# A new global order of the steps of four batches, with 50 dummy matmuls in place of 100

## The diff under test

Only the string SCHEDULE changes. It lists the same real steps in another order and W0.w0 to W0.w49 in place of W0.w0 to W0.w99. The diff is cut to the stage of A2 (first hunk), the stretch from B1.nht to the first scores of B1 (second), that of B2 (third) and that of B3 (fourth).

```diff
-A0.x1 A2.proj A1.ov1 A2.gf A1.og A2.kt A2.pt0 W0.w50 W0.w51 W0.w52 W0.w53 W0.w54 A2.pt1 W0.w55 A1.ot A2.gp A1.pr
-A2.y0 W0.w56 W0.w57 W0.w58 W0.w59 W0.w60 W0.w61 W0.w62 W0.w63 W0.w64 A2.y1 A1.x1 A2.pt2 B0.x1c W0.w65 W0.w66 W0.w67
-W0.w68 W0.w69 W0.w70 W0.w71 W0.w72 W0.w73 W0.w74 A2.pt3 W0.w75 W0.w76 B0.nht B0.pqk A2.dv A2.yt0 A2.yt1 A2.kty0
-A2.kty1 A2.kty2 A2.ht0 A2.ht1 W0.w77 W0.w78 W0.w79 W0.w80 W0.w81 W0.w82 W0.w83 A2.ht2 A2.ok0 W0.w84 A2.ok1
-A2.softmax0 A2.softmax1 W0.w85 W0.w86 W0.w87 W0.w88 W0.w89 W0.w90 A2.qet0 W0.w91 W0.w92 B0.sc0 B0.sc1 B0.sc2 W0.w93
+A1.qet1 A1.r1 A1.r2 A1.r3 A1.ov0 A0.ot A0.pr A0.x1 A2.proj A1.ov1 A2.gf A1.og A2.kt A2.pt0 W0.w25 A2.pt1 W0.w26 A1.ot
+A2.gp A1.pr A2.y0 A1.x1 B0.x1c A2.y1 A2.pt2 B0.nht A2.pt3 B0.pqk A2.dv A2.yt0 A2.yt1 A2.kty0 A2.kty1 W0.w27 A2.kty2
+A2.ht0 A2.ht1 B0.sc0 B0.sc1 W0.w28 W0.w29 A2.ht2 W0.w30 B0.sc2 W0.w31 A2.ok0 A2.ok1 W0.w32 B0.sc3 B0.sc4 W0.w33
...
-A3.pt0 B0.lg A3.pt1 A3.gp B0.gate B0.gt B1.x1c A3.y0 A3.y1 A3.pt2 M0.up0 M0.up1 B1.nht A3.pt3 B1.pqk A3.dv A3.yt0
-A3.yt1 M0.up2 M0.gelu0 A3.kty0 A3.kty1 A3.kty2 M0.up3 M0.up4 A3.ht0 A3.ht1 A3.ht2 B1.sc0 B1.sc1 B1.sc2 A3.ok0
+A3.y0 A3.y1 W0.w49 M0.up0 M0.up1 A3.pt2 M0.up2 B1.nht A3.pt3 B1.pqk A3.dv A3.yt0 A3.yt1 M0.gelu0 A3.kty0 A3.kty1
+A3.kty2 A3.ht0 B1.sc0 B1.sc1 B1.sc2 B1.sc3 A3.ht1 A3.ht2 M0.up3 B1.sc4 M0.up4 A3.ok0 B1.sc5 B1.sc6 B1.sc7 A3.ok1
...
-M0.down10 B1.gt B2.x1c M0.down11 M0.down12 B2.nht B3.x1c M0.down13 B2.pqk M0.down14 M0.down15 B3.nht M0.end0 M0.end1
-M1.up0 M1.up1 M1.up2 M1.gelu0 B2.sc0 B2.sc1 B2.sc2 B2.sc3 M1.up3 B2.sc4 B2.sc5 M1.up4 B2.sc6 M1.gelu1 M1.up5 M1.up6
+B3.x1c M0.down13 B2.pqk M0.down14 M0.down15 B3.nht M0.end0 M0.end1 M1.up0 B2.sc0 M1.up1 M1.up2 B2.sc1 M1.gelu0 M1.up3
+M1.up4 B2.sc2 M1.gelu1 M1.up5 M1.up6 M1.up7 B2.sc3 B2.sc4 B2.sc5 M1.up8 B2.sc6 B2.sc7 B2.sc8 B2.sc9 B2.sc10 M1.up9
...
-M1.gelu5 M1.up13 B3.pqk B2.s0 B2.s1 M1.up14 M1.up15 B2.s2 B2.s3 B2.s4 B2.av0 B2.s5 B2.s6 M1.gelu6 M1.b2 M1.down0
-M1.gelu7 B2.s7 M1.down1 M1.down2 M1.down3 B3.sc0 B3.sc1 M1.down4 B3.sc2 B3.sc3 M1.down5 B3.sc4 B3.sc5 B3.sc6 B2.s8
+B2.sc11 M1.gelu2 M1.up10 M1.up11 M1.gelu3 M1.gelu4 B2.mt M1.up12 M1.gelu5 B3.pqk B2.s0 M1.up13 M1.up14 B2.s1 B2.s2
+B2.s3 B2.s4 B2.av0 B2.s5 B2.s6 M1.up15 B2.s7 M1.gelu6 B3.sc0 B3.sc1 M1.b2 M1.down0 B3.sc2 B3.sc3 B2.s8 B3.sc4 B3.sc5
```

More of the change, by code:

```diff
@@ L63 @@
 SCHEDULE = """
[L64 to L68, removed]
@@ L69 @@
-A1.kty1 A0.qet0 A0.r0 A0.qet1 A1.kty2 A0.r1 A0.r2 A1.ht0 A1.ht1 A0.r3 A0.ov0 A1.ht2 A1.ok0 A1.ok1 A1.softmax0
-A1.softmax1 A0.ov1 A0.og A1.qet0 A1.r0 A1.qet1 A1.r1 A1.r2 A1.r3 A1.ov0 A0.ot W0.w46 W0.w47 W0.w48 W0.w49 A0.pr
-A0.x1 A2.proj A1.ov1 A2.gf A1.og A2.kt A2.pt0 W0.w50 W0.w51 W0.w52 W0.w53 W0.w54 A2.pt1 W0.w55 A1.ot A2.gp A1.pr
-A2.y0 W0.w56 W0.w57 W0.w58 W0.w59 W0.w60 W0.w61 W0.w62 W0.w63 W0.w64 A2.y1 A1.x1 A2.pt2 B0.x1c W0.w65 W0.w66 W0.w67
-W0.w68 W0.w69 W0.w70 W0.w71 W0.w72 W0.w73 W0.w74 A2.pt3 W0.w75 W0.w76 B0.nht B0.pqk A2.dv A2.yt0 A2.yt1 A2.kty0
@@ L74 @@
-A2.kty1 A2.kty2 A2.ht0 A2.ht1 W0.w77 W0.w78 W0.w79 W0.w80 W0.w81 W0.w82 W0.w83 A2.ht2 A2.ok0 W0.w84 A2.ok1
-A2.softmax0 A2.softmax1 W0.w85 W0.w86 W0.w87 W0.w88 W0.w89 W0.w90 A2.qet0 W0.w91 W0.w92 B0.sc0 B0.sc1 B0.sc2 W0.w93
-A2.r0 B0.sc3 B0.sc4 A2.qet1 B0.sc5 B0.sc6 B0.sc7 B0.sc8 B0.sc9 B0.sc10 A2.r1 B0.sc11 A2.r2 A2.r3 A2.ov0 W0.w94
-W0.w95 W0.w96 B0.mt W0.w97 W0.w98 W0.w99 A2.ov1 B0.s0 B0.s1 B0.s2 B0.s3 B0.s4 B0.av0 B0.s5 B0.s6 B0.s7 B0.s8 A2.og
-A2.ot B0.av1 A2.pr A2.x1 B0.s9 B0.s10 B0.av2 B0.s11 A3.proj B0.av3 B0.tr0 B0.tr1 B0.at A3.gf A3.kt B0.pr2 B0.nh2
@@ L79 @@
-A3.pt0 B0.lg A3.pt1 A3.gp B0.gate B0.gt B1.x1c A3.y0 A3.y1 A3.pt2 M0.up0 M0.up1 B1.nht A3.pt3 B1.pqk A3.dv A3.yt0
-A3.yt1 M0.up2 M0.gelu0 A3.kty0 A3.kty1 A3.kty2 M0.up3 M0.up4 A3.ht0 A3.ht1 A3.ht2 B1.sc0 B1.sc1 B1.sc2 A3.ok0
-M0.gelu1 B1.sc3 B1.sc4 M0.up5 A3.ok1 A3.softmax0 B1.sc5 A3.softmax1 B1.sc6 B1.sc7 M0.up6 M0.up7 A3.qet0 A3.r0
-A3.qet1 B1.sc8 A3.r1 M0.up8 M0.up9 B1.sc9 B1.sc10 B1.sc11 A3.r2 A3.r3 A3.ov0 M0.gelu2 M0.up10 M0.up11 M0.gelu3 B1.mt
-A3.ov1 M0.gelu4 M0.up12 M0.gelu5 B1.s0 M0.up13 M0.up14 B1.s1 B1.s2 B1.s3 B1.s4 B1.av0 B1.s5 B1.s6 B1.s7 B1.s8 B1.av1
@@ L84 @@
-B1.s9 B1.s10 B1.av2 A3.og B1.s11 A3.ot M0.up15 B1.av3 M0.gelu6 M0.b2 B1.tr0 B1.tr1 M0.down0 A3.pr M0.gelu7 M0.down1
-B1.at M0.down2 B1.pr2 M0.down3 M0.down4 B1.nh2 M0.down5 B1.lg M0.down6 M0.down7 A3.x1 M0.down8 B1.gate M0.down9
-M0.down10 B1.gt B2.x1c M0.down11 M0.down12 B2.nht B3.x1c M0.down13 B2.pqk M0.down14 M0.down15 B3.nht M0.end0 M0.end1
-M1.up0 M1.up1 M1.up2 M1.gelu0 B2.sc0 B2.sc1 B2.sc2 B2.sc3 M1.up3 B2.sc4 B2.sc5 M1.up4 B2.sc6 M1.gelu1 M1.up5 M1.up6
-B2.sc7 B2.sc8 B2.sc9 M1.up7 M1.up8 B2.sc10 M1.up9 M1.gelu2 B2.sc11 M1.up10 M1.up11 B2.mt M1.gelu3 M1.gelu4 M1.up12
@@ L89 @@
-M1.gelu5 M1.up13 B3.pqk B2.s0 B2.s1 M1.up14 M1.up15 B2.s2 B2.s3 B2.s4 B2.av0 B2.s5 B2.s6 M1.gelu6 M1.b2 M1.down0
-M1.gelu7 B2.s7 M1.down1 M1.down2 M1.down3 B3.sc0 B3.sc1 M1.down4 B3.sc2 B3.sc3 M1.down5 B3.sc4 B3.sc5 B3.sc6 B2.s8
-B2.av1 B3.sc7 B3.sc8 B3.sc9 B2.s9 M1.down6 B2.s10 B2.av2 B2.s11 M1.down7 M1.down8 B3.sc10 B3.sc11 M1.down9 B2.av3
-M1.down10 B2.tr0 B2.tr1 B3.mt M1.down11 B2.at M1.down12 B2.pr2 M1.down13 B3.s0 M1.down14 B3.s1 B3.s2 B3.s3 B2.nh2
-M1.down15 M1.end0 B3.s4 B2.lg M1.end1 M2.up0 M2.up1 B2.gate B3.av0 B3.s5 B3.s6 M2.up2 B3.s7 B3.s8 M2.gelu0 M2.up3
@@ L94 @@
[L94 to L98, removed]
@@ L99 @@
-M3.up13 M3.up14 M3.up15 M3.gelu6 M3.b2 M3.down0 M3.gelu7 M3.down1 M3.down2 M3.down3 M3.down4 M3.down5 M3.down6
-M3.down7 M3.down8 M3.down9 M3.down10 M3.down11 M3.down12 M3.down13 M3.down14 M3.down15 M3.end0 M3.end1
+W0.w0 W0.w1 W0.w2 W0.w3 W0.w4 W0.w5 W0.w6 W0.w7 W0.w8 W0.w9 A0.proj A1.proj A0.gf W0.w10 A0.kt W0.w11 A0.pt0 A0.pt1
+W0.w12 A1.gf A0.gp W0.w13 A1.kt A1.pt0 W0.w14 W0.w15 W0.w16 A1.pt1 A1.gp A0.y0 A0.y1 A0.pt2 A0.pt3 A1.y0 A1.y1 A1.pt2
+A0.dv A0.yt0 W0.w17 A0.yt1 A0.kty0 A0.kty1 W0.w18 A0.kty2 A0.ht0 A0.ht1 W0.w19 W0.w20 A1.pt3 W0.w21 A0.ht2 A0.ok0
@@ new lines @@
+A0.ok1 A0.softmax0 A0.softmax1 A1.dv A1.yt0 A1.yt1 A1.kty0 A0.qet0 A1.kty1 A0.r0 A1.kty2 A0.qet1 A0.r1 A0.r2 A1.ht0
+A1.ht1 A0.r3 A1.ht2 A0.ov0 A1.ok0 A1.ok1 A1.softmax0 A0.ov1 A1.softmax1 A1.qet0 W0.w22 A0.og W0.w23 A1.r0 W0.w24
+A1.qet1 A1.r1 A1.r2 A1.r3 A1.ov0 A0.ot A0.pr A0.x1 A2.proj A1.ov1 A2.gf A1.og A2.kt A2.pt0 W0.w25 A2.pt1 W0.w26 A1.ot
+A2.gp A1.pr A2.y0 A1.x1 B0.x1c A2.y1 A2.pt2 B0.nht A2.pt3 B0.pqk A2.dv A2.yt0 A2.yt1 A2.kty0 A2.kty1 W0.w27 A2.kty2
+A2.ht0 A2.ht1 B0.sc0 B0.sc1 W0.w28 W0.w29 A2.ht2 W0.w30 B0.sc2 W0.w31 A2.ok0 A2.ok1 W0.w32 B0.sc3 B0.sc4 W0.w33
@@ new lines @@
+A2.softmax0 W0.w34 W0.w35 A2.softmax1 A2.qet0 W0.w36 B0.sc5 B0.sc6 A2.r0 A2.qet1 B0.sc7 B0.sc8 B0.sc9 B0.sc10 A2.r1
+A2.r2 B0.sc11 A2.r3 A2.ov0 W0.w37 W0.w38 W0.w39 W0.w40 B0.mt A2.ov1 W0.w41 B0.s0 B0.s1 W0.w42 B0.s2 B0.s3 B0.s4 B0.av0
+B0.s5 B0.s6 B0.s7 W0.w43 A2.og A2.ot B0.s8 B0.av1 B0.s9 B0.s10 B0.av2 B0.s11 A2.pr B0.av3 W0.w44 B0.tr0 B0.tr1 A2.x1
+W0.w45 A3.proj B0.at W0.w46 B0.pr2 A3.gf A3.kt A3.pt0 B0.nh2 A3.pt1 B0.lg A3.gp B0.gate B0.gt B1.x1c W0.w47 W0.w48
+A3.y0 A3.y1 W0.w49 M0.up0 M0.up1 A3.pt2 M0.up2 B1.nht A3.pt3 B1.pqk A3.dv A3.yt0 A3.yt1 M0.gelu0 A3.kty0 A3.kty1
@@ new lines @@
+A3.kty2 A3.ht0 B1.sc0 B1.sc1 B1.sc2 B1.sc3 A3.ht1 A3.ht2 M0.up3 B1.sc4 M0.up4 A3.ok0 B1.sc5 B1.sc6 B1.sc7 A3.ok1
+M0.gelu1 M0.up5 M0.up6 M0.up7 A3.softmax0 A3.softmax1 A3.qet0 M0.up8 M0.up9 B1.sc8 B1.sc9 B1.sc10 A3.r0 A3.qet1
+M0.gelu2 A3.r1 B1.sc11 M0.up10 A3.r2 A3.r3 M0.up11 A3.ov0 M0.gelu3 M0.gelu4 M0.up12 B1.mt M0.gelu5 A3.ov1 A3.og B1.s0
+B1.s1 M0.up13 M0.up14 B1.s2 B1.s3 B1.s4 B1.av0 B1.s5 B1.s6 A3.ot B1.s7 B1.s8 B1.av1 B1.s9 M0.up15 B1.s10 B1.av2 B1.s11
+B1.av3 M0.gelu6 M0.b2 B1.tr0 B1.tr1 M0.down0 A3.pr B1.at M0.gelu7 M0.down1 M0.down2 B1.pr2 M0.down3 M0.down4 B1.nh2
@@ new lines @@
+M0.down5 B1.lg M0.down6 M0.down7 M0.down8 B1.gate M0.down9 M0.down10 B1.gt B2.x1c A3.x1 M0.down11 M0.down12 B2.nht
+B3.x1c M0.down13 B2.pqk M0.down14 M0.down15 B3.nht M0.end0 M0.end1 M1.up0 B2.sc0 M1.up1 M1.up2 B2.sc1 M1.gelu0 M1.up3
+M1.up4 B2.sc2 M1.gelu1 M1.up5 M1.up6 M1.up7 B2.sc3 B2.sc4 B2.sc5 M1.up8 B2.sc6 B2.sc7 B2.sc8 B2.sc9 B2.sc10 M1.up9
+B2.sc11 M1.gelu2 M1.up10 M1.up11 M1.gelu3 M1.gelu4 B2.mt M1.up12 M1.gelu5 B3.pqk B2.s0 M1.up13 M1.up14 B2.s1 B2.s2
+B2.s3 B2.s4 B2.av0 B2.s5 B2.s6 M1.up15 B2.s7 M1.gelu6 B3.sc0 B3.sc1 M1.b2 M1.down0 B3.sc2 B3.sc3 B2.s8 B3.sc4 B3.sc5
@@ new lines @@
+B2.av1 M1.gelu7 M1.down1 B3.sc6 B3.sc7 B3.sc8 B2.s9 B2.s10 B2.av2 B3.sc9 M1.down2 M1.down3 B2.s11 M1.down4 B3.sc10
+B3.sc11 M1.down5 B2.av3 M1.down6 B2.tr0 B2.tr1 B3.mt M1.down7 M1.down8 M1.down9 B2.at M1.down10 M1.down11 M1.down12
+B2.pr2 B3.s0 B3.s1 M1.down13 B3.s2 M1.down14 B3.s3 B3.s4 B3.av0 B3.s5 B2.nh2 M1.down15 M1.end0 B3.s6 B3.s7 B2.lg
+M1.end1 M2.up0 M2.up1 B3.s8 B3.av1 B3.s9 B3.s10 B3.av2 B3.s11 B2.gate M2.up2 M2.gelu0 M2.up3 M2.up4 M2.gelu1 M2.up5
+M2.up6 M2.up7 M2.up8 M2.up9 M2.gelu2 M2.up10 M2.up11 M2.gelu3 M2.gelu4 B3.av3 M2.up12 M2.gelu5 M2.up13 B3.tr0 B2.gt
@@ new lines @@
```

(6 more changed lines are left out.)

## The program it belongs to

```python
# A: gated slot attention, 8 heads of 16, 64 slots
q, k, v = silu(x @ Wq), silu(x @ Wk), x @ Wv
log_f = log_sigmoid(x @ Wf1 @ Wf2); s = 1 - exp(log_f)
# scan 1: hk = hk*exp(g) + k s^T ; ok = q hk ; qv = softmax(ok)
# scan 2: hv = hv*exp(g) + s v^T ; ov = qv hv
out = rmsnorm(ov * sigmoid(x @ Wg1 @ Wg2)) * norm_w @ Wo
x = layernorm(x + out)
# B: causal attention, 16 heads of 8
nx = layernorm(x) * ln1_w + ln1_b
x_b = x + softmax(mask(q k^T / sqrt(8))) v @ Wo + bo
# M: top-2 gates over 8 experts, every expert computed densely
nx2 = layernorm(x_b) * ln2_w + ln2_b
for e in range(8):
    moe += (gelu(nx2 @ fc1[e] + b1) @ fc2[e] + b2) * gates[..., e]
out = layernorm(x + (x_b + moe))
```

## Baseline

| | before |
|---|---|
| median of 3 runs | 481.74 us (478.75 to 487.69) |
| span of the profiled execution, slowest core | 478.4 us |
| spans of the 8 cores | 465.0 to 478.4 us |
| TensorE matmul busy | 407.6 us, 85% |
| VectorE busy | 269.6 us, 56% |
| ScalarE busy | 150.4 us, 31% |
| GpSimd busy | 87.2 us, 18% |

### Its profile

How to read it: one execution, slowest core, us unless ns; L and a number is a source line. 1 busy time by engine, 2 the same in 40 slices (tenths; PEclk the granted TensorE clock), 3 DMA queues, 4 the chain that set the end, 5 groups by cost and what they waited for, 6 DMA issues and landing times.

```text
span 478.4 us, 6554 instructions; the slowest of 8 cores (465.0 to 478.4 us)
## 1 busy us (share of the span) xinstructions
PE 407.6 (85%) x2588; PEld 301.4 (63%) x2588; DVE 269.6 (56%) x717; ACT 150.4 (31%) x198; POOL 87.2 (18%) x125
## 2 busy tenths in 40 slices
PE   5869999878999995782999997649888999987995
PEld 5628787855977453371657677525655576787685
DVE  0357655366668124674466447736954277766853
ACT  1771201053110336131003671111370226912420
POOL 5661302281120213220010110700000000000000
PEclk9999975899799667686559999965995599999999
DMA  7000000003820000025000000250050000000000
GB/s 162 25 1 1 1 1 0 1 22 105 275 47 1 2 12 0 0 24 44 0 1 0 3 1 1 27 51 1 2 66 2 1 3 13 1 1 1 11 1 11
DMA packets 11098, 11.09 MB, mean 23 GB/s; under 512 B 892, under 2 KB 10300, under 8 KB 10812
## 3 DMA queue, kind: packets, MB, share of 16 engines
q1 hardware_dynamic: 11068, 10.68, 11.2%
HBM read 6.90 MB, written 0.52 MB: 16 GB/s over the span
## 4 chain that ended last, share of the span: by engine, by line
PE 70%; DVE 13%; DMA 6%; SPq 4%; issue 3%; ACT 2%; POOL 1%; POOLq 0%; DVEq 0%; ACTq 0%
PE ps L507 66%; DMA Qst_attn<-parts_attn 4%; DVE hx L1199 4%; SPq L477 2%; SPq L475 2%; DMA arena<-arena 1%; PE ps L632 1%; DVE arena L924 1%; DMA k_proj<-in_k_proj 1%; PE ps L584 1%; DVE arena L912 1%; DVE arena L934 1%; DVE nmax_attn L1108 1%; DMA Qst_attn<-mT_attn 1%; DVE nh_attn L891 1%
## 5 line engine op out<-in xcount | busy, mean ns | idle before, releaser
L507 PE MATMUL ps<-arena 128*128 128x128 f32 (+11 forms) x578 | 88.8, 322 | 9.7 <-DMA arena<-arena 3.1
L507 PEld LDWEIGHTS ps<-arena 128*128 128x128 f32 (+4 forms) x578 | 61.7, 182 | 23.7 <-issue 13.7
L1199 DVE TENSOR_SCALAR hx<-ps,fc1bs 128x256 f32<-128x256 f32 x128 | 55.0, 478 | 20.2 <-PE ps L507 20.0
L507 PE MATMUL ps<-fc2s,hx 128*128 128x128 f32 (+1 forms) x536 | 66.3, 280 | 0.0
L507 PEld LDWEIGHTS ps<-fc2s,hx 128*128 128x128 f32 (+1 forms) x536 | 63.6, 196 | 0.5 <-issue 0.2
L507 PE MATMUL ps<-nx2T_attn,fc1s 128*128 128x256 f32 x192 | 53.4, 423 | 0.3 <-DVE hx L1199 0.3
L1361 ACT ACTIVATE hx<-hx 128x1024 f32<-128x1024 f32 x32 | 32.8, 1052 | 37.2 <-DVE hx L1199 37.2
L507 PEld LDWEIGHTS ps<-nx2T_attn,fc1s 128*128 128x128 f32 x192 | 39.0, 215 | 6.8 <-issue 0.9
L1211 DVE SCALAR_TENSOR_TENSOR acc<-ps,gatesm,acc 128x128 f32<-128x128 f32 x64 | 21.9, 347 | 32.4 <-PE ps L507 32.1
L507 PE MATMUL ps<-k_masks 128*128 128x256 bf16 (+1 forms) x96 | 36.9, 384 | 0.0
L1108 DVE TENSOR_REDUCE nmax_attn<-ps 128x2 f32<-128x512 f32 (+1 forms) x36 | 23.5, 684 | 17.3 <-PE ps L507 17.1
(11 more groups left out here) (312 smaller groups left out, 588.0 us busy)
## 6 DMA issues: line engine op xcount, KB each, us to landing
fc1s<-in_fc SPq DMA_DIRECT2D x1, 2048.0 KB, 7.4
fc2s<-in_fc SPq DMA_DIRECT2D x1, 2048.0 KB, 12.5
Qst_attn<-parts_attn SPq DMA_DIRECT2D x18, 64.0 KB
Kst_attn<-parts_attn SPq DMA_DIRECT2D x18, 64.0 KB
arena<-arena SPq DMA_DIRECT2D x12, 64.0 KB
out_dram<-xo SPq DMA_DIRECT2D x4, 128.0 KB, 1.8
k_gates<-in_k_gates SPq DMA_DIRECT2D x1, 453.0 KB, 5.9
arena<-in_x_T SPq DMA_DIRECT2D x3, 128.0 KB, 2.4
```

Source lines behind the costliest of these rows:

```text
L507: return nc.tensor.matmul(o, l, r, start=start, stop=stop, skip_group_check=onto)
L1199: last = V.tensor_scalar(hx[:, e, f, :], bank[6 + (u + 1) % 2][:, k * N:(k + 1) * N], fc1bs[:, e * FC + f:e * FC + f + 1], None, ALU.add)
```

## Timing with the edit

Slower: a run takes 2.5% more time than it did.

The new order takes 492.18 us (median of 4 executions, 489.05 to 493.64) against 480.25 us before (median of 4): a ratio of 1.0247, with a 95% interval of 1.0181 to 1.0313. It is 12 us slower, at the edge of what counts as slower by over 2%. The ratios leave out executions in a slower state of the chip, which the medians in us count, and in what follows a ratio differs from the quotient of the medians by up to 0.7%.

A forecast was written before the change was run, and what follows sets the result against it. It took TensorE as the fullest engine (407.6 us of 478.4, 70% of the chain of waits). From 481.7, minus 7 for dummies, plus 4 for waits gave 479; better packing took 2 more: 477 us, range 464 to 490.

The forecast's parts named there:

- what comes back: Before first scores of B1, B2, B3: less work ahead while DMA stacks Q and K, so TensorE waits more; plus 4 us.
- The waits of B1, B2 and B3: TensorE's waits for stacked Q and K grow by 2.6, 1.7 and some 3 us, 7 in all; half taken back.
- the 2 us for a better packing: Scores packed slightly better against ups: 2 us less, from 479 to 477 us.
- The dummies: 7 us won: Fifty dummies removed, most at 80 to 118 us: 13.7 us of TensorE time, half won, as others only filled waits.
- The clock, left as it was: Granted clock, dipping in slices between 156 and 252 us, stays unchanged, since real short matmuls also surround its dips.
- The other side that it named: Fewer dummies: half clock for 30 us more TensorE work at 80 to 200 us, costing 15 us: 492 us; slower 0.16.

## Afterwards

### Why the prediction was wrong

**Main cause.** The new order puts the first two score steps of batch 0's attention (B0.sc0, B0.sc1) ahead of the transpose and the matmuls of batch 2's slot attention (A2.ht2, ok0, ok1). These scores need Q and K stacked by the DMA queue. TensorE takes its queue in order, so it stood idle for 9.8 us on the slowest core (7.3 to 12.3 on the eight) and held A2's ready work behind the wait. On five cores it then ran the next 38 matmuls at half clock, a granted clock of 0.50 (10.93 us; 5.9 before). With those scores alone moved behind ok1 the kernel took 479.7 us in place of 492.2; with two scores alone moved forward in the old order, all 100 dummies kept, it took 489.5 us against 479.9, and there these 38 matmuls took about as long as before on every core, so the loss does not need them to be slow. The held work and the half clock together cost 10 to 12 us, the whole of the measured loss.

**The step that failed: what comes back.** The prediction asked what the new order leaves between each stacking and its first score, and went through the attentions of batches 1, 2 and 3 (B1, B2 and B3). It left out B0, the one pair that had no DMA wait before and so did not show in the row of waits it started from. From the split of B0's Q and K to its first score it was 20.4 us before (median, taken core by core) with enough work in between, and 17.1 us after, most of it the DMA round, whose landing ended the wait. A wait that the old profile doesn't show is the one that a new order can make.

**The waits of B1, B2 and B3: the size was right, the price is open.** It expected them to grow by 7 us and counted 4 us. On the slowest cores they grew from 19.4 to 26.8 us (30.9 + 5.7, less B0's 9.8), by 7.4 us. (An up was put at 0.85 us; by the row of before that this rests on, 53.4 us for 192 matmuls, it is 1.1, which would have made the expected growth over 8.) The first scores came no later after their split: 19.0, 18.1 and 15.9 us before and 18.5, 18.3 and 15.9 after, core by core. The DMA round sets that stretch, and the ups moved behind it are done later. What this costs is hidden by the clock. From A3's projection to the end the new order is 3.8 us quicker in the profiled executions (2.3 core by core, 295.7 to 293.4), not 4 us slower. But 2.5 us of work have moved out of this stretch, and the median core is at half clock for 22.7 us less in it (84.3 to 61.6). In the traces of all the runs, the cores with 65 to 75 us at half clock in this stretch took 294.3 us (median of 12) with the old order of these steps and 296.9 (6) with the new one; with 56 to 65 us it is 289.5 (5) against 293.6 (15). So the 4 us may well be there, beside a gain from the clock. No run moves these scores alone, and the 2 us for a better packing lie in the same stretch, so neither term is shown or refuted.

**The dummies: 7 us won.** A2's projection comes 5.6 us earlier (97.3 to 91.7), so the term was near, but by luck: the reason given does not hold. Most was expected from 80 to 118 us, where dummies were thought to fill waits by half. With 25 of them out of there and nothing else changed the time was 481.6 us against 479.2 (ratio 1.0067, interval 0.9994 to 1.0140): no gain from 6.9 us of TensorE time, as half clock in the stretch rose from 3.4 to 6.8 us to about 20.6 on five cores. The gain up to A2's projection goes with the clock instead. Before, a core with no half clock up to there took 88.0 us, one with 10.2 us of it 93.6 and one with 20.5 us 97.8. After, four cores with 3.4 us took 89.3 to 91.3, one with 10.2 us 92.1 and one with 20.5 us 98.4. At the same half clock the two orders are nearly alike, but the median core has 6.8 us of it in place of 18.8. Why it has less is not shown.

**The clock, left as it was.** That failed too. Half clock up to B0's last score rose from 30.7 to 46.1 us. The Trainium skill ("TensorE: Matmul & The Clock Gate", the section "HAM oscillation — how this bites in real kernels") describes a wait for a DMA after which the matmuls behind it run throttled. By that rule the trace agrees: the first four score matmuls behind the wait took 0.60 or 0.61 us on all eight cores (0.39 before), and core 2 had a granted clock of 0.50 at 130 to 150 us. On three cores it was back at full when the 38 matmuls had hardly begun. With the same wait filled by 44 dummies the clock stayed at 1.00, the 38 matmuls took 5.84 us, and from batch 1's output to batch 3's projection it took 72.5 us in place of 79.4 (before: 64.8). So of the 14.6 us by which this stretch grew, about 7 were the clock, 2.5 three steps that the new order has in it and the old one behind it, and some 5 the block: as an estimate, 12 us of loss, a little more than half of it by the clock. That rests on one execution with the wait filled, the quickest of four (481.4 to 527.1 us).

**The other side that it named.** The prediction's slow case was 492 us, from 30 us more at half clock through fewer dummies. The number came out, by luck, the mechanism only in part. Between 80 and 200 us the median core was at half clock for 52.8 us in place of 43.0, 10 us more and not 30. Over the whole span half clock fell, from 123.7 to 106.0 us, and the new order with each dummy doubled to 100 took 493.6 us, no better. But the old order thinned to 50 dummies took 488.8 us (median of five, four of them at 486.2 to 493.2, no interval), so in another order the count does matter. Why cores of one execution differ so much in the first 100 us, where three cores of the changed kernel ran 20 to 31 us at half clock, one 10 and four 3.4, stays open.

### What to carry to other kernels

Where an engine takes its work in a fixed order, a step that waits on a DMA must stand behind the work that is ready at that time: check each such step by the time from issue to landing (here 16 to 19 us from the split to the first score), those with no wait in the old profile first. "DMA: Bandwidth & Descriptors" of the Trainium skill, in its section "Rules for kernel authors", says to issue early and wait late; here moving three steps behind ready work was worth 12.4 us. A dummy matmul inside a wait kept the clock for what followed (38 matmuls in 5.84 us in place of 10.93); whether that pays in the time of the whole kernel is not shown. Fifty more where TensorE was busy anyway gave no time back (493.6 us). So judge dummies by place and not by number, and move the wait first.

### What the hardware showed that was not expected

- The same program differs by 17 us between the cores of one execution (473.3 to 490.7 us after), much of it by when the granted clock fell: from A1's output to A3's projection one core took 70.6 us with 13.7 at half clock, another 82.8 with 41.6.
- TensorE busy time fell by 17.5 us and the kernel got 12 us slower. Removing 25 dummies, 6.9 us of work, from a stretch left it almost 4 us longer on five of eight cores (34.0 to 34.2 us, against 30.1 to 30.6 on six before).
- The granted clock took only two levels in these records, 1.2 and 2.4 GHz; the 38 matmuls of ok0 and ok1 took 10.93 us at the lower and 5.84 us at the higher.
